# Two chosen experts per batch row, with weights addressed from a register, in a fused attention and mixture-of-experts kernel

### Which function is being tuned?

```python
x = x + attention(conditioning(x))      # LoRA linear, 32 heads of 128 in 8 groups, causal, rotary
h = polyval(coeffs, x)                  # degree 7, elementwise
ratio = mean|h[:, 38:]| / mean|h[:, :38]|                       # per row
scores = softmax(concat(h, ratio) @ gate_w + gate_b)            # 3 experts
top_val, top_idx = top_k(scores, 2);  top_val /= sum(top_val)   # per token
pre = h @ w1[e] + b1[e]                                         # e = 0, 1, 2
act = tanh(pre[0]), gelu(pre[1]), silu(pre[2])
expert_out[e] = act[e] @ w2[e] + b2[e]
for i in range(2):
    j = top_idx[:, 0, i]                # token 0 of a row chooses for the whole row
    moe += top_val[..., i] * expert_out[j, row]
out = x + moe
```

### What was edited?

Each batch row now has two tiles, one for each expert that token 0 of the row chose. The number of the expert is read from SBUF into a register, on TensorE, ScalarE, VectorE and GpSimd. In the up and in the down pass the row's activations are stationary and the expert's weights move, from an address worked out from the register. VectorE adds the expert's b1 to the up result; ScalarE runs all three functions on each tile, and the two that were not chosen write to a trash tile; TensorE turns the tile by four transposes, and ScalarE and VectorE split it into high and low parts. GpSimd adds the expert's b2 times its share to the row. One polynomial half moves between engines in the second half of the batch, and the 12 weight buffers of the second layer are loaded and rounded at other steps, partly on GpSimd.

The order of the items changes too: the first half of the batch ends at item 39 instead of 47, its gate runs in steps 54 and 55 instead of 62 and 63, and six of the 16 up passes stand in steps 60 to 65.

```diff
-ORDER = [(0, 0), (0, 1), (1, 0), (1, 1), (2, 0), (3, 0), (3, 1), (2, 1)]
+ORDER = [(0, 0), (0, 1), (1, 0), (2, 0), (3, 0), (3, 1), (2, 1), (1, 1)]
 def final_item(b):
-    return 44 + b if b < HB else 56 + b
+    return 36 + b if b < HB else 56 + b
+GATE_STEP, LOGIT_STEP = 54, 55
-UNITS = [(0, 0), (1, 0), (2, 0), (2, 1), (1, 1), (0, 1)]
-UPS_AT = {62: (0,), 63: (1,), 64: (2,), 65: (3, 4), 66: (5, 6), 67: (7,)}
+TILES = TOP * B
+UPS_AT = {60 + u: (u,) for u in range(6)}
+def functions_of(r):
+    i, j = TOP * r, TOP * r + 1
+    if r % 2 == 0:
+        return [(1, i), (0, i), (1, j), (0, j), (2, i), (2, j)]
+    return [(2, i), (2, j), (1, i), (0, i), (1, j), (0, j)]
+        def load_chosen(eng, u):
+            eng.wait_ge(s_chosen, u // (TOP * HB) + 1)
+            return eng.value_load(chosen[0:1, u:u + 1], min_val=0, max_val=NE - 1)
...
-            def expert(j):                       # ScalarE
...
-                func = (ACT.Tanh, ACT.Gelu, ACT.Silu)[e]
-                act.activation(a_f[:, j % 2 * C:(j % 2 + 1) * C], bank(j % 2), func,
-                               bias=bias_col[:, KT + e * KT + f:KT + e * KT + f + 1]).then_inc(s_act, 1)
+            def apply(i):
+                f, u = FUNCTIONS[i]
+                if u not in experts:
+                    experts[u] = load_chosen(act, u)
+                act.wait_ge(s_pre, u + 1)
...
+                other = experts[u] - f
+                to = ((other * other + 3) >> 2).with_bounds(min_val=0, max_val=1) * (trash_at[i % 2] - tile_at[u % SLOTS]) + tile_at[u % SLOTS]
+                act.activation(arena[:, bass.ds(to, C)], pre_of(u), (ACT.Tanh, ACT.Gelu, ACT.Silu)[f]).then_inc(s_applied, 1)
+            def a_hi(u):
...
+                act.copy(a_hl[u % 2][0][:], bank(TURN_BANKS[u % 2])).then_inc(s_a_hi, 1)
...
+            def add_b1(u):                       # VectorE
+                e = load_chosen(dve, u)
...
+                dve.tensor_tensor(pre_of(u), bank(u % 2), b1_bc[:, bass.ds(e * C, C)], ALU.add).then_inc(s_pre, 1)
...
+            def moving(to, pairs, slot, e):      # TensorE
+                for k, (s_h, s_l) in enumerate(pairs):
+                    at = e * (KT * C) + (slot + k) * C
+                    w_hi, w_lo = W_hi[:, bass.ds(at, C)], W_lo[:, bass.ds(at, C)]
+                    pe.matmul(to, s_h, w_hi, start=(k == 0), stop=False)
+                    pe.matmul(to, s_l, w_hi, start=False, stop=False)
+                    ins = pe.matmul(to, s_h, w_lo, start=False, stop=(k == KT - 1))
+                return ins
+            def up(u):
+                r = u // TOP
+                experts[u] = load_chosen(pe, u)
...
+                at = lambda k: slice(k * B * P + r * P, k * B * P + (r + 1) * P)
+                moving(bank(u % 2), [(hT_hi[:, at(k)], hT_lo[:, at(k)]) for k in range(KT)], 0, experts[u]).then_inc(s_up, 1)
+            def turn(u):
+                pe.wait_ge(s_applied, APPLIED[u])
...
+                for k in range(KT):
+                    ins = pe.transpose(bank(TURN_BANKS[u % 2], k * P, (k + 1) * P), arena[:, a + k * P:a + (k + 1) * P], ident[:])
+                ins.then_inc(s_aT, 1)
+            def down(u):
...
+                moving(bank(DOWN_BANKS[u % 2]), [(hi[:, k * P:(k + 1) * P], lo[:, k * P:(k + 1) * P]) for k in range(KT)],
+                       12, experts[u]).then_inc(s_down, 1)
```

Behind the steps TensorE now runs:

```diff
+            up(6)
+            turn(0)
+            turn(1)
+            h2_transposes(4)
+            up(7)
+            down(0)
...
+            turn(5)
+            gate_products(1)
+            down(4)
+            turn(6)
+            logits(1)
+            down(5)
+            turn(7)
+            down(6)
+            down(7)
+            up(8)
+            up(9)
+            up(10)
+            up(11)
+            turn(8)
+            turn(9)
+            up(12)
+            down(8)
...
+            for u in range(12, TILES):
+                if u + 1 < TILES:
+                    turn(u + 1)
+                down(u)
```

More of the change, by code:

```diff
@@ L192, in adaln_attention_moe @@
         router = sb("router", 176)
-        chosen = sb("chosen", B * NE)
+        chosen = sb("chosen", TILES, mybir.dt.int32)
+        shares = sb("shares", TILES)
         assert place[0] <= nc.sbuf_usable_end, place[0]
@@ L352, in over_b, with h2_of, square_of, even_of @@
             return v.unsqueeze(1).to_broadcast([P, HB, NE])
+        def h2_of(r):
+            return (h2[r % 2] if r < HB + 2 else late_h2[r % 2])[:].rearrange("p (k t) -> p k t", k=KT)
+        def square_of(r):
+            if r < HB:
+                return square[:].rearrange("p (k t) -> p k t", k=KT)
+            return spare_v[:, :, 7] if r % 2 == 0 else probs[0][:].rearrange("p (k t) -> p k t", k=KT)
+        def even_of(r):
+            if r < HB:
+                return even[:].rearrange("p (k t) -> p k t", k=KT)
+            return spare_v[:, :, 6] if r % 2 == 0 else probs[1][:].rearrange("p (k t) -> p k t", k=KT)
+        def row_of(r):
+            return acc[:, r * C:(r + 1) * C].rearrange("p (k t) -> p k t", k=KT)
+        def pre_of(u):
+            return pre[u if u < 8 else 4 + u % 4][:]
+        def load_chosen(eng, u):
+            eng.wait_ge(s_chosen, u // (TOP * HB) + 1)
+            return eng.value_load(chosen[0:1, u:u + 1], min_val=0, max_val=NE - 1)
         def load_adapters(eng, rows):
@@ L458, in split_hi @@
                 if kind == "D":
-                    act.wait_ge(s_Y, (60, 64, 64)[which])
+                    act.wait_ge(s_Y, ITEMS)
                 hi, _ = weights(slot_of(kind, which, slot_part), 0, C)
@@ L585, in _ @@
                 for i, c in enumerate(CHUNKS):
-                    if c[0] == n:
+                    if c[0] == n and not STAY - KT <= i < APART:
                         split_hi(i)
@@ L589, in _ @@
                     terms(r)
-                if n == 62:
-                    gate_evacuate(0)
+                if n == LOGIT_STEP + 1:
+                    route_exp(0)
                 if n == 64:
-                    route_exp(0)
-            expert(8)
-            expert(9)
+                    for i in range(0, 6):
+                        apply(i)
+                if n == 65:
+                    terms(4)
+                    for i in range(6, 12):
+                        apply(i)
+                if n == 66:
+                    terms(5)
+                    terms(6)
+            for i in range(APART, len(CHUNKS)):
+                split_hi(i)
+            a_hi(0)
+            a_hi(1)
+            terms(7)
+            h2T_evacuate(4)
+            for i in range(12, 18):
+                apply(i)
+            a_hi(2)
+            h2T_evacuate(5)
+            a_hi(3)
+            h2T_evacuate(6)
+            for i in range(18, 24):
+                apply(i)
             h2T_evacuate(7)
-            expert(10)
-            expert(11)
-            gate_evacuate(1)
+            for u in range(4, 7):
+                a_hi(u)
             route_exp(1)
[L601 to L605, removed]
+            a_hi(7)
+            for i in range(24, 32):
+                apply(i)
+            a_hi(8)
+            a_hi(9)
+            for i in range(32, 38):
+                apply(i)
+            a_hi(10)
+            for i in range(38, 42):
+                apply(i)
+            a_hi(11)
+            apply(42)
+            a_hi(12)
+            for i in range(43, 48):
+                apply(i)
+            for u in range(13, TILES):
+                a_hi(u)
         @block.vector
@@ L695, in poly_third @@
             def poly_third(r, i):
-                to, row = h2[r % 2][:], acc[:, r * C:(r + 1) * C]
+                to, row = h2_of(r), row_of(r)
+                sq, ev = square_of(r), even_of(r)
                 if i == 0:
@@ L757, in route_logits, with route_experts, route_shares @@
                 dve.tensor_tensor(g_sub3, g_log, over_e(g_m), ALU.subtract).then_inc(s_gmax, 1)
-            def route_ranks(half):
+            def route_experts(half):
+                p0, p1, p2 = (g_log[:, :, e] for e in range(NE))
+                dve.tensor_tensor(g_a01, p0, p1, ALU.is_ge)
+                dve.tensor_tensor(g_a02, p0, p2, ALU.is_ge)
+                link(dve.tensor_tensor(g_a12, p1, p2, ALU.is_ge))
+                dve.tensor_tensor(g_f0, g_a01, g_a02, ALU.mult)
+                dve.tensor_tensor(g_l2, g_a02, g_a12, ALU.mult)
+                dve.scalar_tensor_tensor(out=g_f1, in0=g_a01, scalar=-1.0, in1=g_a12, op0=ALU.add, op1=ALU.mult)
+                link(dve.scalar_tensor_tensor(out=g_l1, in0=g_a12, scalar=-1.0, in1=g_a01, op0=ALU.add, op1=ALU.mult))
+                dve.scalar_tensor_tensor(out=g_x, in0=g_f0, scalar=-2.0, in1=g_f1, op0=ALU.mult, op1=ALU.add)
+                link(dve.scalar_tensor_tensor(out=g_y, in0=g_l2, scalar=2.0, in1=g_l1, op0=ALU.mult, op1=ALU.subtract))
+                to = chosen[:, half * TOP * HB:(half + 1) * TOP * HB].rearrange("p (b i) -> p b i", i=TOP)
```

(231 more changed lines are left out.)

382 lines of the change are left out of this document (188 added, 194 removed).

### Where does the old version spend its time?

One profiled execution on the slowest core, in us unless ns is written; L12 is line 12 of the kernel. 1 busy time (PEld: TensorE's weight loads), 2 busy tenths in 40 slices (PEclk: granted clock), 3 DMA queues, 4 the chain that ended last, 5 costly groups with the idle time before them and its releaser, 6 DMA issues.

```text
span 796.9 us, 11466 instructions
## 1 busy us (share of the span) xinstructions
PE 759.6 (95%) x3865; PEld 638.1 (80%) x3865; DVE 435.3 (55%) x735; ACT 413.9 (52%) x1064; POOL 503.7 (63%) x401
## 2 busy tenths in 40 slices
PE   5899999999999999999999999999989975989998
PEld 4688888888888888888888888888867754768886
DVE  3734545544555455444554555666875754877334
ACT  4446665565555655665655566566757523432110
POOL 4579879576566767777965676677877742752220
PEclk9999999999999999999999999999999977999999
DMA  7514001120101111121221002110123210100001
GB/s 206 176 49 170 13 27 54 53 54 14 27 27 39 55 40 41 56 78 53 80 54 27 28 27 76 31 54 14 54 64 108 70 64 0 53 1 27 27 0 53
DMA packets 45354, 42.77 MB, mean 54 GB/s; under 512 B 3874, under 2 KB 33074, under 8 KB 45298
## 3 DMA queue, kind: packets, MB, share of 16 engines
q1 hardware_dynamic: 44578, 41.19, 17.4%
q10 hardware_dynamic: 432, 0.59, 0.3%
q0 software_dynamic: 288, 0.27, 0.1%
HBM read 39.94 MB, written 2.10 MB: 53 GB/s over the span
## 4 chain that ended last, share of the span: by engine, by line
PE 78%; DVE 10%; ACT 5%; issue 4%; SPq 2%; DMA 1%; ACTq 0%; DVEq 0%
PE psum L998 23%; PE psum L1000 22%; PE psum L999 22%; PE psum L1120 6%; PE psum L1107 3%; ACT probs L575 2%; DVE pT_lo L824 1%; DVE neg_max L837 1%; DVE oT_lo L821 1%; DVE probs L832 1%; DVE even L703 1%; ACT even L509 1%; DVE even L706 1%; DVE router L741 1%; ACT square L503 1%
## 5 line engine op out<-in xcount | busy, mean ns | idle before, releaser
L998 PE MATMUL psum<-hT_hi,W_hi 128*128 128x512 f32 x416 | 169.9, 409 | 10.6 <-ACT a_f L543 10.6
L909 POOL TENSOR_TENSOR W_lo<-raw,W_hi 128x512 fp32r<-128x512 f32 x120 | 158.8, 1342 | 24.0 <-ACT W_hi L462 23.9
L575 ACT ACTIVATE probs<-probs,neg_max 128x128 f32<-128x128 f32 x256 | 99.8, 391 | 135.0 <-DVE neg_max L837 135.0
L970 POOL TENSOR_TENSOR probs<-probs,row_inv 128x512 f32<-128x512 f32 x64 | 69.5, 1086 | 151.2 <-DVE row_inv L693 151.2
L1000 PE MATMUL psum<-hT_hi,W_lo 128*128 128x512 f32 x416 | 164.3, 395 | 0.0
L999 PE MATMUL psum<-hT_lo,W_hi 128*128 128x512 f32 x416 | 164.0, 394 | 0.0
L939 POOL TENSOR_TENSOR rot_s<-rot_s,tables 128x512 f32<-128x512 f32 x80 | 106.5, 1332 | 5.8 <-ACT rot_s L491 5.6
L818 DVE TENSOR_TENSOR acc<-psum,acc 128x512 f32<-128x512 f32 x64 | 44.2, 690 | 117.5 <-PE psum L1000 117.2
L998 PE MATMUL psum<-W_hi,oT_hi 128*128 128x512 f32 x256 | 102.4, 400 | 6.0 <-DVE oT_lo L821 6.0
L999 PE MATMUL psum<-W_lo,oT_hi 128*128 128x512 f32 x256 | 101.6, 397 | 0.0
L1000 PE MATMUL psum<-W_hi,oT_lo 128*128 128x512 f32 x256 | 101.1, 395 | 0.0
(11 more groups left out here) (162 smaller groups left out, 1439.2 us busy)
## 6 DMA issues: line engine op xcount, KB each, us to landing
raw<-in_L_attn_Wq SPq DMA_DIRECT2D x40, 256.0 KB, 2.8
raw<-in_L_attn_Wo SPq DMA_DIRECT2D x40, 256.0 KB, 2.7
raw<-in_L_ffn_w SPq DMA_DIRECT2D x24, 256.0 KB, 2.6
raw<-in_L_attn_Wk SPq DMA_DIRECT2D x10, 256.0 KB, 2.9
raw<-in_L_attn_Wv SPq DMA_DIRECT2D x10, 256.0 KB, 2.9
acc<-in_x SPq DMA_DIRECT2D x4, 512.0 KB, 5.8
out<-acc SPq DMA_DIRECT2D x8, 256.0 KB, 2.0
x_early<-x_T SPq DMA_DIRECT2D x4, 256.0 KB, 5.9
```

The costliest lines, as they stand in the source:

```text
L575: ins = act.activation(probs[q][:, r * P:(r + 1) * P], probs[q][:, r * P:(r + 1) * P], ACT.Exp, bias=neg_max[:, col:col + 1], accum_out=ro ...
L909: pool.tensor_tensor(packed_view(lo, kind), split_view(raw_of(i), kind), packed_view(hi.bitcast(F32), kind), ALU.subtract).then_inc(s_lo, 1)
L970: pool.tensor_tensor(v, v, row_inv[:, q * REP:(q + 1) * REP].unsqueeze(2).to_broadcast([P, REP, P]), ALU.mult).then_inc(s_probs, 1)
L998: pe.matmul(to, s_h, m_h, start=first and i == 0, stop=False)
```

### How long did it take before?

| | before |
|---|---|
| time, median of 3 runs | 796.29 us (795.64 to 797.66) |
| time of the profiled execution | 798.59 us |
| span of the profiled execution | 796.9 us |
| TensorE matmul busy | 759.6 us (95%), 3865 instructions |
| TensorE weight load busy | 638.1 us (80%) |
| VectorE busy | 435.3 us (55%) |
| ScalarE busy | 413.9 us (52%) |
| GpSimd busy | 503.7 us (63%) |
| share of TensorE in the chain that ended last | 78% |

### Faster or slower?

New time over old: 0.9636, so faster.

The changed kernel took 767.77 us (766.75 to 767.91, 4 runs) against 795.96 us (793.97 to 797.66, 4 runs) for the kernel before: a ratio of 0.9636, 95% interval 0.962 to 0.9652, or 28.2 us less.

What follows compares the result with a forecast made beforehand. The prediction took TensorE to set the end, busy throughout from 740 to 760 us. From 796 us it took 36 us of TensorE work, added 7 us for registers and 3 us for idle time: 770 us, range 748 to 802.

Steps and rivals of the forecast that it cites:

- the one that it named first: Experts' up and down matmuls on TensorE: two chosen experts per row instead of three, 576 matmuls to 384, saving 43 us.
- TensorE's work: TensorE over the whole kernel: 43 us of expert matmuls saved, 7 us of turns added, net 36 us less.
- 7 us of transposes added: Turning tiles on TensorE: 16 added turns of four transposes, 0.44 us per four, so 7 us.
- Reading the expert's number into registers and working out addresses: Every up or down: estimated 0.4 us each, some 13 us on TensorE, of which half shows; 7 us in the sum.
- The prediction's way to a slower kernel: TensorE's matmul issue: register arithmetic holds it at 0.33 us instead of 0.222, ending near 808 us; chance of slower 0.20.
- More idle time while the second half's rows are prepared: TensorE during preparation of rows 4 to 7: idle and half-clock stretches stay about as long; 3 us more allowed.
- ScalarE's three functions per tile: ScalarE, first half: 48 functions, 33 us against 16.4 us, plus table loads, compete with preparing rows 4 to 7.

### Why was the prediction right, and where two of its terms were not?

The prediction was 770 us, and the kernel took 767.77 us. The main cause is the one that it named first: a third of the experts' matmuls, 192 of 576, is gone from TensorE, and TensorE sets the end, where the changed kernel keeps it busy for 59.27 of the 60 us from 700 to 760 us. With those 192 matmuls alone put back the changed kernel took 803.81 us, 36.0 us more, and lay 0.9% above the kernel before (ratio 1.0089, 1.0069 to 1.011).

- TensorE's work, forecast at 36 us less (43 us of matmuls gone, 7 us of transposes added): right. Its matmul busy time fell from 759.6 to 722.9 us, by 36.7 us. Four transposes took 0.44 to 0.45 us, as before.
- Reading the expert's number into registers and working out addresses, 7 us on TensorE: wrong; this is the term that was mis-sized. It was an estimate that no row carried, and no run shows it. With fixed addresses in place of register loads and address arithmetic on TensorE the kernel took 767.65 us against 767.77 us, and matmuls start 0.227 us apart either way. The prediction's way to a slower kernel, register arithmetic that holds matmuls to 0.33 us each and ends near 808 us, falls with this.
- More idle time while the second half's rows are prepared, 3 us: TensorE's idle time did rise, by 5.9 us over the span, from 37.3 to 43.2 us, but neither where nor by what the prediction said. It had ScalarE's three functions per tile compete with the preparation of those rows. With one function per tile instead of three, ScalarE had 31 us less to do and the kernel took 766.63 us, 1.1 us less and not clear of noise. The rise lies earlier: from 580 to 620 us TensorE was idle for 13.7 us instead of 5.0 us, and from 620 to 720 us for 14.9 us instead of 18.4 us. The longest wait in the earlier stretch is 7.5 us, of the first up pass for GpSimd's low parts of all three experts' weights; no run took it away, so what it costs in the end stays open. In the later stretch GpSimd held TensorE too: from 668 to 689 us it splits four weight buffers, makes two rows of polynomial and adds b2 in one queue, and with the b2 additions left out the kernel took 763.41 us, 4.4 us less.
- The item order, to which the sum gave no term: the kernel before, with the new order alone, took 792.52 us, a ratio of 0.9945 (0.9925 to 0.9965), some 4 us less.

That the sum came within 2.2 us is in part luck. It put 10 us beside TensorE's work, 7 us for registers and 3 us for idle time. What the profiles show in their place is 5.9 us of idle time, none of it from registers, in which the gain from the item order, the wait of the first up pass and the b2 additions already stand; the sum priced none of these three.

The kernel with the matmuls put back and the kernel before with the new order run the same number of expert matmuls in the same item order, and lie 11.3 us apart (803.81 - 792.52). That is what the rest of the change costs, if the effects add up. Its known parts, read in the changed kernel, are 7 us of transposes, 4.4 us of b2 additions and at most about 1 us of functions; the earlier gate and the wait of the first up pass were not measured apart.

GpSimd's instructions are long: in the changed kernel a subtraction of two 128x512 float32 operands takes 1.323 us there (L1081), and an addition of that size, one operand from PSUM, 0.689 us on VectorE (L949), a factor of 1.9. The Trainium skill, page "GPSIMD Engine Reference", section "3.1 Elementwise — side-by-side cycle accounting", gives a ratio of 1.96 for an addition of 2048 columns; this trace agrees, with 1.92.

### What carries over to other kernels?

Where one engine is busy up to the end, count its instructions in the end stretch and price them by start-to-start distance; work taken out there comes out almost whole (36 of 43.6 us here), while 31 us taken from an engine off the path gave 1.1 us. Weights moving from a register's address cost a stream of 512-column matmuls nothing here, so computing only what was chosen was worth its bookkeeping. But a first pass whose expert is known only at run time waits for the weights of all experts; it waited 7.5 us here, though no run measured what that costs in the end. Put the small added work, such as a bias that is chosen at run time, on the queue that has slack at that moment, and not on the one that the next step waits for: four instructions per row on GpSimd cost 4.4 us. No run here moved them to another engine.

### What did the runs show of the hardware that was not expected?

Register addresses cost TensorE nothing that shows: 767.77 us with them and 767.65 us without, at 0.227 us from matmul to matmul.

VectorE's instructions slow down while GpSimd works. In the timeline of VectorE in the changed kernel (start us, length us, what), the same polynomial step on rows 4, 5 and 6 reads:

```profile
662.35 1.41 DVE L956 SCALAR_TENSOR_TENSOR h<-h,coef,acc 128x512 f32<-128x512 f32 x1
...
667.49 0.75 DVE L956 SCALAR_TENSOR_TENSOR h<-h,coef,acc 128x512 f32<-128x512 f32 x1
...
677.15 1.67 DVE L956 SCALAR_TENSOR_TENSOR late_h<-late_h,coef,acc 128x512 f32<-128x512 f32 x1
```

GpSimd's timeline in those stretches (with its idle time and releaser in brackets):

```profile
661.85 1.37 POOL L1135 TENSOR_TENSOR probs<-probs,coef 128x512 f32<-128x512 f32 x1
663.29 1.63 POOL L1136 TENSOR_TENSOR probs<-probs,probs 128x512 f32<-128x512 f32 x1
668.39 5.49 POOL L1081 TENSOR_TENSOR W_lo<-W_apart,W_hi 128x512 fp32r<-128x512 f32 x4 [3.47 <-ACT W_hi L533]
...
676.65 1.63 POOL L1136 TENSOR_TENSOR spare<-spare 128x512 f32<-128x512 f32 x1
```

Row 5's step, 0.75 us, falls into GpSimd's idle gap that ends at 668.39 us; the other two, 1.41 and 1.67 us, run beside GpSimd. The kernel without the b2 additions bears this out: the same step on row 7 took 1.41 us beside GpSimd's addition of b2, and 0.75 us when GpSimd ran only copies of four columns in its place.

The Trainium skill, page "GPSIMD Engine Reference", section "8. Key points", says that GpSimd shares its SBUF interfaces with VectorE and contends with VectorE instructions that have two SBUF inputs; that step has two, and this trace agrees, with 0.75 us alone against 1.41 to 1.67 us together.
